# A fused vision block on one core: new instruction orders from the third normalisation on, squares on three engines, and an addition that leaves two accumulator banks by three engines

**Profile.** How to read it: one execution, slowest core, us unless ns; L and a number is a source line. 1 busy time by engine, 2 the same in 40 slices (tenths; PEclk the granted TensorE clock), 3 DMA queues, 4 the chain that set the end, 5 groups by cost and what they waited for, 6 DMA issues and landing times.

```text
span 207.5 us, 3486 instructions
## 1 busy us (share of the span) xinstructions
PE 181.6 (87%) x1265; PEld 76.4 (37%) x1265; DVE 141.2 (68%) x311; ACT 110.7 (53%) x183; POOL 75.5 (36%) x105
## 2 busy tenths in 40 slices
PE   6986679869999899999999889799889999999880
PEld 4324632234254222222245568352233454332220
DVE  2468888769658848888976885856356257574852
ACT  2198848404787966453027676736675555555000
POOL 8480097620870130414553297673304500000000
PEclk9999655587999999999999996999999999999999
DMA  5629338000000000000000000000000000202022
GB/s 163 173 54 134 52 108 329 0 0 3 0 0 5 0 3 0 0 0 3 0 0 5 0 0 3 0 0 3 2 0 0 3 0 5 49 0 52 0 54 51
DMA packets 5761, 6.50 MB, mean 31 GB/s; under 512 B 2008, under 2 KB 5368, under 8 KB 5616
## 3 DMA queue, kind: packets, MB, share of 16 engines
q1 hardware_dynamic: 5024, 5.62, 10.5%
q10 hardware_dynamic: 720, 0.66, 1.4%
HBM read 4.01 MB, written 1.05 MB: 24 GB/s over the span
## 4 chain that ended last, share of the span: by engine, by line
PE 58%; DVE 20%; ACT 8%; issue 6%; POOL 4%; DMA 2%; DVEq 0%; SPq 0%; ACTq 0%
PE ps L722 7%; PE ps L382 6%; PE ps L893 5%; PE ps L673 5%; PE ps L940 5%; PE ps L927 5%; PE ps L589 3%; PE ps L367 3%; PE ps L570 2%; ACT hidden_of_all_tokens L392 2%; DVE hidden_of_all_tokens L1296 2%; ACT hidden_of_all_tokens L1103 2%; PE ps L853 2%; PE ps L692 2%; DMA x_resid<-in_x 2%
## 5 line engine op out<-in xcount | busy, mean ns | idle before, releaser
L1705 DVE SCALAR_TENSOR_TENSOR gated_x<-ps,bn_shift_negated,hidden_of_all_tokens 128x512 f32<-128x512 f32 x32 | 22.5, 745 | 16.2 <-PE ps L930 16.0
L1201 ACT ACTIVATE hidden_of_all_tokens<-ps,bn_shift,bn_scale 128x512 f32<-128x512 f32 x32 | 23.1, 773 | 14.0 <-PE ps L893 14.0
L1103 ACT ACTIVATE hidden_of_all_tokens<-ps,weights 128x512 f32<-128x512 f32 x32 | 19.9, 685 | 9.1 <-PE ps L673 8.9
L1557 DVE TENSOR_TENSOR hidden_of_all_tokens<-hidden_of_all_tokens,ps 128x512 f32<-128x512 f32 x32 | 20.5, 682 | 5.8 <-PE ps L692 5.7
L386 POOL TENSOR_TENSOR hidden_of_all_tokens<-hidden_of_all_tokens 128x512 f32<-128x512 f32 x16 | 18.1, 1149 | 15.9 <-DVE hidden_of_all_tokens L404 12.1
L392 ACT ACTIVATE hidden_of_all_tokens<-ps,weights 128x512 f32<-128x512 f32 x16 | 10.9, 683 | 23.8 <-PE ps L382 23.1
L411 DVE TENSOR_TENSOR x_normed<-hidden_of_all_tokens 128x512 f32<-128x512 f32 x16 | 12.5, 782 | 12.6 <-ACT hidden_of_all_tokens L394 12.4
L893 PE MATMUL ps<-x_normed,weights 64*64 64x512 f32 x128 | 20.8, 598 | 0.3 <-ACT hidden_of_all_tokens L1201 0.2
L382 PE MATMUL ps<-hidden_of_all_tokens,weights 128*128 128x512 f32 x32 | 16.9, 624 | 2.3 <-POOL hidden_of_all_tokens L386 1.3
L940 PE MATMUL ps<-gated_x,weights 64*64 64x512 f32 x32 | 16.5, 595 | 2.0 <-DVE x_resid L1713 1.4
L673 PE MATMUL ps<-x_normed,weights 64*64 64x512 f32 x128 | 17.4, 612 | 1.0 <-ACT hidden_of_all_tokens L1103 1.0
(11 more groups left out here) (289 smaller groups left out, 383.9 us busy)
## 6 DMA issues: line engine op xcount, KB each, us to landing
weights<-in_weights SPq DMA_DIRECT2D x1, 2087.5 KB, 8.1
out_x<-x_resid SPq DMA_DIRECT2D x8, 128.0 KB, 2.4
hidden_of_all_tokens<-hidden_of_all_tokens SPq DMA_DIRECT2D x7, 128.0 KB, 3.7
x_resid<-in_x ACTq DMA_DIRECT2D x4, 128.0 KB, 3.5
x_resid<-in_x SPq DMA_DIRECT2D x4, 128.0 KB, 3.7
weights<-in_weights SPq DMA_DIRECT2D x1, 419.0 KB, 6.1
taps_shifted<-taps_padded SPq DMA_DIRECT2D x9, 18.1 KB
weights<-in_weights SPq DMA_DIRECT2D x1, 130.0 KB, 2.3
```

Source lines behind the costliest of these rows:

```text
L1103: act.activation(HID[:, cols(t)], tile_of(t, Z_BANK), ACT.Gelu, bias=w("b1", cols=slice(p, p + 1))).then_inc(gelu_done, 1)
L1201: act.activation(h1_tile(t), tile_of(t, Z1_BANK), ACT.Relu, bias=bn_c[:, p:p + 1], scale=bn_a[:, p:p + 1]).then_inc(h1_ready, 1)
L1557: dve.tensor_tensor(HID[:, cols(t)], HID[:, cols(t)], cb, ALU.mult).then_inc(hs_ready, 1)
L1705: dve.scalar_tensor_tensor(HW[:, t % PAIRS].rearrange("p (b n) -> p b n", n=N), tile_of(t, Z2_BANK).rearrange("p (b n) -> p b n", n=N), ne ...
```

**Starting point.**

| What | Value |
|---|---|
| median of three runs | 209.35 us (208.19 to 209.94) |
| the profiled execution | 209.46 us, span 207.5 us |
| PE busy | 181.6 us (87%) |
| DVE, ACT, POOL busy | 141.2, 110.7, 75.5 us |
| share of the chain of waits | PE 58%, DVE 20%, ACT 8%, issue 6%, POOL 4%, DMA 2% |
| third normalisation to its last scaling | about 104 to 115 us |
| attention | about 113 to 141 us |
| fourth normalisation | about 133 to 151 us |
| router | about 149 to 159 us |
| dense FFN to the last addition | about 147 to 204 us |

**Task.**

```
x = x + gated_conv(ln_c(x))             # block 1: sigmoid gates, a 0.85 quantile of |x| per image
t = tokens(x)
t = t + moe(ln_t(t))                    # block 2: 8 experts, top 2, gelu
x = x + attention(ln_c(x))              # block 3: 8 heads of 16 channels
t = t + dense_ffn(ln_t(t))              # block 4: 8 experts, all of them, mixed by a softmax

# attention                             # dense_ffn
k = softmax(k over pixels)              feat = mean(x over the batch)
q = softmax(q over a head's 16)         w = softmax(feat @ Wr + br)       # per pixel, 8 experts
context = k^T v      per image          h = relu(bn1(x @ W1[e] + b1[e]))
out = q context, all heads              h = relu(bn2(h @ W2[e] + b2[e]))
return Wo out + bo                      y = h @ Wo[e] + bo[e];  return sum_e w[e] * y
```

**Modification.** It touches everything from the third normalisation (n = 2) on. The orders of PE, ACT, DVE and POOL are written anew. In short:

- The squares of quarters (n, q) = (2,0), (2,1), (2,3), (3,2) are taken by ACT straight out of PSUM (DVE's copy of that quarter waits for it), that of (3,3) by DVE; (2,2), (3,0), (3,1) stay on POOL. The logarithm and the exponential are two functions now, with other work between them.
- The two weight products leave n = 2: `middle_scale_spread` comes after `attend(0)`, `router_bias` after `queries_back(7)`.
- `queries(0)` follows the centring of quarter 3, ahead of the later variances; query maxima come ahead of key maxima; POOL's order is no longer a strict alternation.
- `UPS_AHEAD` is 3; `keep_clock` of the router goes; FW's first tile is DVE's, the other three ACT's, and each scaling of the first four steps waits for its own tile alone; `f_down(0)` comes after up(3).
- The addition of a quarter: DVE adds bank 4, ACT copies bank 5 to a buffer (HALF), POOL adds HALF; in the last quarter DVE adds both. The next quarter's first down waits for DVE's addition and ACT's copy. The last two mids both stand ahead of down(13), in banks 0 and 1.

```diff
-UPS_AHEAD = 5
+UPS_AHEAD = 3
...
+        HALF = REL[:, N:]
...
-            return 3 if n == 3 else 2 + q % 2
+            return (3, 3, 3, 7)[q] if n == 3 else 2 + q % 2
...
+        def ln_act_square(act, n, q):
+            act.wait_ge(xc_ready, 4 * n + q + 1)
+            if 4 * n + q:
+                act.wait_ge(sq_ready, 4 * n + q)
+            if n:
+                act.wait_ge(t_ready, 4 * n)
+            x, of = centered(n, q)
+            act.activation(of(SQ), x, ACT.Square).then_inc(sq_ready, 1)
...
+            if (n, q) in ACT_SQUARES:
+                dve.wait_ge(sq_ready, 4 * n + q + 1)
...
+        def ln_dve_square(dve, n, q):
...
+            dve.tensor_tensor(SQ[:, cols(q)], XC[:, cols(q)], XC[:, cols(q)], ALU.mult).then_inc(sq_ready, 1)
...
+        ACT_SQUARES = ((2, 0), (2, 1), (2, 3), (3, 2))
...
+        def middle_tile(t):
+
+            return PS[:, Z1_BANK[t % 2]] if t // 2 == STEPS - 1 else tile_of(t, Z2_BANK)
...
-            pe.matmul(PS[:, 6, 0:PAIRS * C], w("mean"), a2_diag[:, :, :].rearrange("p g c -> p (g c)"), start=True, stop=True).then_inc(a2_ready, 1)
...
+            def middle_scale_spread():
...
+                pe.matmul(PS[:, 0, 0:PAIRS * C], w("mean"), a2_diag[:, :, :].rearrange("p g c -> p (g c)"), start=True, stop=True).then_inc(a2_ready, 1)
...
+            def router_bias():
...
+                for p in range(PAIRS):
+                    last = pe.matmul(PS[0:E, 1, 0:P].rearrange("p (d c) -> p d c", d=HALVES), c2_rows[:, p],
+                                     pair("f_wo", p, C).unsqueeze(1).to_broadcast([P, HALVES, C]), start=p == 0, stop=p == PAIRS - 1)
+                last.then_inc(fbias_ready, 1)
...
+                if s == 1:
+                    pe.wait_ge(fb_out, 1)
...
-                if p == 0 and u:
-                    pe.wait_ge(x4_ready, 2 * u)
+                if s == 0:
+                    pe.wait_ge(fw_dve, 1)
+                    pe.wait_ge(fw_act, 3)
+                elif p == 0:
+                    pe.wait_ge(x4_ready, 2 * u - 1)
+                    pe.wait_ge(fw_act, 3 + u)
...
+            ln_pe_var(pe, 2, 0)
+            ln_pe_center_crossed(pe, 2)
+            ln_pe_var(pe, 2, 1)
+            ln_pe_center_crossed(pe, 3)
+            queries(0)
+            ln_pe_var(pe, 2, 2)
...
+            attend(0)
+            middle_scale_spread()
...
+            queries_back(7)
+            router_bias()
+            center3(1)
...
+            ln_pe_var(pe, 3, 2)
+            ln_pe_var(pe, 3, 3)
+            f_route(0)
+            f_up(0)
+            f_route(1)
+            f_route(2)
+            f_route(3)
+            f_up(1)
+            f_logits_turn()
             f_mid(0)
-            pe.wait_ge(t3_out, 1)
+            f_up(2)
+            f_weights_turn()
+            f_parts_turn()
+            f_bias_spread()
             f_weights_spread(0)
             f_weights_spread(1)
-            f_bias_spread()
+            f_up(3)
             f_weights_spread(2)
             f_weights_spread(3)
-            f_up(3)
+            f_mid(1)
+            f_down(0)
+            f_mid(2)
             f_up(4)
-            for s in range(STEPS):
+            f_down(1)
...
+            for s in range(2, STEPS):
                 if s + UPS_AHEAD < STEPS:
                     f_up(s + UPS_AHEAD)
-                if s + 1 < STEPS:
-                    if s == 0:
-                        pe.wait_ge(fb_out, 1)
+                if s < STEPS - 2:
                     f_mid(s + 1)
-                if s == 0:
-                    pe.wait_ge(fw_dve, 2)
-                    pe.wait_ge(fw_act, 2)
+                if s == STEPS - 3:
+                    f_mid(STEPS - 1)
                 f_down(s)
...
+            def f_half_out(u):
+                act.wait_ge(wo_done, PAIRS * (u + 1))
+                act.activation(HALF[:, cols(u)], PS[:, Y2_BANK[1]], ACT.Copy).then_inc(fw_act, 1)
...
+            f_h1(2, 0)
+            f_bias_out()
+            f_weights_out(1)
+            f_h1(2, 1)
+            f_weights_out(2)
+            f_weights_out(3)
+            f_h1(3, 0)
+            f_h1(3, 1)
+            f_h1(4, 0)
+            f_h1(4, 1)
+            for s in range(5, STEPS):
+                if s >= 7 and s % PAIRS == 3:
+                    f_half_out(s // PAIRS - 1)
                 f_h1(s)
...
+            F_WEIGHTS_OF = ((fw_dve, 1), (fw_act, 1), (fw_act, 2), (fw_act, 3))
+
+            def f_scale(s, half):
...
+                if s < PAIRS:
+                    dve.wait_ge(*F_WEIGHTS_OF[p])
+                dve.scalar_tensor_tensor(HW[:, t % PAIRS].rearrange("p (b n) -> p b n", n=N), middle_tile(t).rearrange("p (b n) -> p b n", n=N),
+                                         neg_c2[:, e:e + 1], FW[:, e].unsqueeze(1).to_broadcast([P, 2, N]), ALU.max, ALU.mult).then_inc(hw_ready, 1)
...
+            def f_add(u):
+                dve.wait_ge(wo_done, PAIRS * (u + 1))
+                dve.wait_ge(bias_added, 2 * u + 2)
+                if u:
+                    dve.wait_ge(x4_ready, 2 * u)
+                dve.tensor_tensor(X[:, cols(u)], PS[:, Y2_BANK[0]], X[:, cols(u)], ALU.add).then_inc(x4_ready, 1)
...
+            def f_add_last():
+                f_add(NQ - 1)
+                dve.wait_ge(x4_ready, 2 * NQ - 1)
+                dve.tensor_tensor(X[:, cols(NQ - 1)], PS[:, Y2_BANK[1]], X[:, cols(NQ - 1)], ALU.add).then_inc(x4_ready, 1)
...
+            f_weights_out(0)
+            f_scale(0, 0)
+            f_scale(0, 1)
+            f_scale(1, 0)
...
+            for s in range(3, STEPS):
+                f_scale(s, 0)
+                f_scale(s, 1)
+                if s % PAIRS == 0:
                     f_add(s // PAIRS - 1)
-            f_add(NQ - 1)
+            f_add_last()
...
-            for q in range(NQ):
-                ln_pool_square(pool, 2, q)
+            ln_pool_square(pool, 2, 2)
...
             queries_sub(0)
-            for i in range(1, BH):
-                queries_sub(i)
-                queries_norm(i - 1)
+            queries_sub(1)
+            queries_norm(0)
+            queries_sub(2)
+            queries_norm(1)
+            queries_sub(3)
+            queries_norm(2)
+            queries_sub(4)
+            queries_sub(5)
+            queries_norm(3)
+            queries_norm(4)
+            queries_sub(6)
+            queries_norm(5)
+            queries_sub(7)
+            queries_norm(6)
+            queries_norm(7)
             ln_pool_square(pool, 3, 0)
-            queries_norm(BH - 1)
...
-                ln_pool_square(pool, 3, u)
+            ln_pool_square(pool, 3, 1)
...
+            for u in range(NQ - 1):
+                pool.wait_ge(fw_act, 4 + u)
+                pool.wait_ge(x4_ready, 2 * u + 1)
+                pool.tensor_tensor(X[:, cols(u)], X[:, cols(u)], HALF[:, cols(u)], ALU.add).then_inc(x4_ready, 1)
```

552 lines of the change are left out of this document (299 added, 253 removed).

**Predicted.** POOL's passes were taken to bound the attention and PE the steady FFN. Gains of 3.8 up to the fourth normalisation's last scaling, 4.6 and 1.2, less 0.6 for handovers, took 209.46 to 200.5 us, range 196.8 to 206.0.

**Outcome.** Faster: a run takes 3.4% less time than it did.

The median went from 209.64 us (208.19 to 211.73; the three runs from before the change and a fourth) to 201.94 (201.37 to 203.18, four runs): ratio 0.966, 95% interval 0.959 to 0.974. The forecast was 200.5 within 196.8 to 206.0.

What follows compares the result with a forecast made beforehand.

Steps and rivals of the forecast that it cites:

- A: Third normalisation to POOL's first subtraction: weight products leave, squares go to ACT, queries follow at once; 4.2 us earlier.
- The squares' price: Third normalisation: one square on ACT out of PSUM was taken at 0.65 us, between 0.58 and 0.72.
- B: Attention, first subtraction to last division: passes stay 17.0 us, waits grow to 6.5; 23.5 us, giving back 0.3.
- The term on the mixing product: Attention: mixing product kept at 3.56 us rather than 1.8 at full clock; beside POOL's passes, freeing at most 0.5.
- C: Last division to the fourth normalisation's last scaling: weight products and PE work +1.9, squares about 1.9 back; 12.0 against 11.87.
- D: Last scaling to down(3)'s end: 15 groups 12.9, router products 2.7, softmax 1.4; 17.0 us, a gain of 4.6.
- E: down(3) to the last down: 32 groups, 27.5, seams close; 28.5 us against 29.7, a gain of 1.2.
- the tail: End of the dense FFN: the last two mids stand earlier, so about 1.0 us is lost there.
- F: Last down's end to the span's end: last two additions and transfer out stay, change 0.
- handovers: Between engines along the chain: up to 0.2 us on about 15 steps against 0.05 in the replay, +0.6.
- R1: Attention: its earlier start is eaten by ACT's strict order; about -6, 203.5 us; chance 0.20.
- R2: Router and FFN: PE's clock falls, each FFN step at 1.2 GHz costing 2.57 more; five give 213.3 us; chance 0.06.

Runs made afterwards that it cites:

- e5: Changed kernel with two neighbours swapped on ACT (exponential of quarter 1 before square of quarter 3) and two on DVE (scaling 1 before copy 3): 201.08 us.
- e6: Changed kernel with the two weight products put back into the third normalisation: 203.36 us.
- e3: Changed kernel with all eight squares of the third and fourth normalisation on POOL again: 203.10 us.
- e1: Changed kernel with the old orders from the third normalisation to the fourth's last scaling; router, dense FFN and additions stay new: 204.24 us.
- e9: e5 with ACT copying query tile 2 ahead of the values and DVE taking maximum 2 and sum 1 ahead of the keys' second half: 203.75 us.
- e12: e5 with the router's bias product moved from the fourth normalisation into PE's gap before the second keys' turn: 201.50 us.
- e2: Changed kernel with router, dense FFN and additions put back to the old orders; third to fourth normalisation stay new: 207.06 us.
- e7: Changed kernel with five ups ahead of the first down instead of three: 205.59 us.
- e4: Changed kernel with both PSUM banks of a quarter added by DVE again, the next quarter's first down waiting for both: 203.17 us.
- e10: e5 with the logits turned ahead of up(1) and the weights' turns ahead of up(2): 205.93 us.
- e11: e10 with two unread products put between mid(0) and the turn of the weights: 202.86 us.
- e8: Changed kernel with the two unread products put back between up(2) and the turn of the router's weights: 202.55 us.

**Why the prediction was right, step by step.**

**A, right in kind, 0.8 short.** 6.84 instead of 6.05. The squares' price was right (two in 1.28; 0.65 was taken). The step that failed is `queries(0)` following "at once" with its copy, with nothing else on ACT: ACT's order, printed above the prediction, has a third square ahead of the query copies, and the sum left out that it waits for POOL's square of quarter 2. That square took 1.57 beside a scaling, as 1.58 in the earlier trace rows. The Trainium skill, "SBUF — State Buffer", section "Who interferes with whom", has a DVE operation with two SBUF inputs and a GpSimd operation that reads SBUF lock each other out; the prediction weighed that for the subtractions and not for this square. The trace agrees again: 1.57 against 1.04 for the same pass alone. e5 shows the wait's price: 0.60 at the first subtraction, 0.57 at the end.

Where A's 3.4 us come from is not what the prediction had. It counted on the weight products leaving this stretch, and with the first one back in it (e6) the first subtraction did not move. It moved squares to ACT, and with all squares on POOL (e3) the first subtraction was earlier than here and 0.3 later than in e5. By elimination the gain lies in the order, with `queries(0)` and its copies and maxima ahead of the later quarters. No run tried that alone.

**B, a gain where a small loss was forecast.** 22.74 instead of 23.5. POOL's passes took 17.4 instead of 17.0, since a subtraction beside a scaling took 1.51; that is 0.45 of the up to 1.0 that the prediction left to its range. The waits were estimated at 6.5 and came to 5.3. The term on the mixing product failed openly: 3.56 was taken, 2.08 measured, with the clock at 1.00. e1 shows that the fall of the clock goes with the old attention orders; that PE's denser work is the cause was not tried apart, nor whether the shorter product gave anything. e9 shows that POOL's waits are not the whole bound: with two of them shortened the keys' chain took over.

**C, right in the sum; its two terms were both too large.** 12.13 for 12.0. The prediction put 1.9 more, for the weight products and other work of PE, against 1.9 back for the squares. Measured, both weight products together are 1.17 (e6), nearly all of it the router's bias, which alone is 1.16 (e12): behind the last division PE runs nearly without gaps, so that product is on the path. The squares are 0.77 (e3). That the errors cancel is luck.

**D, right in kind, 0.8 short.** 17.82 for 17.0. Of 17.82, fifteen groups are 12.9; router products and what PE waits for them are 4.9, and 4.1 was taken. What was lost before was named rightly: with the old orders D goes back up to 22.58 in e2, its clock at 1.00 there. With five ups ahead alone it is 22.90 in e7, but there the clock fell too.

**E, right.** 28.78 for 28.5; the seams are worth 1.19 (e4), the tail lost 1.3 where 1.0 was taken (seven groups behind the last up took 7.31 instead of 6.0). **F** was right.

**Sum.** -9.0 was forecast from block 2's end on, -8.34 measured. A and D missed by 0.8 each and E and C by 0.4 together; B gave 0.8 back, and 0.6 was covered by what had been added for handovers, at no place in particular. So the total is closer than its parts, and that is luck. The rest of the distance to the timed median is the part ahead of block 2's end, which nobody changed.

**Rivals.** R1 fell: the attention's earlier start was not eaten (41.71 to T3, 45.34 before). R2 did not come; the changed kernel's window over the router shows 1.00:

```profile
150.00:160.00 10.00, 9.78 (x82) 3.62 (x78) 6.23 (x19) 6.52 (x11) 4.97 (x8) 1.00 0.01 2
```

e7 and e10 show how near it lies: in both a gap of PE was followed by a clock at 0.54 to 0.59. But a gap alone does not tell: the changed kernel has PE busy for 0.83 of the 2 us from 120 on, less than in e7's window (1.38 of 2), and its clock stayed at 1.00 there and behind it. The Trainium skill, "TensorE: Matmul & The Clock Gate", in its section on the clock gate lets activity release the throttle; in e10 the clock came back with PE busy for 5.00 of every 5 us, which agrees.

**What to carry to other kernels.**

Where engines run fixed orders, cost a moved instruction by the gap it lands in: the router's bias was free in the keys' gap and cost 1.16 behind the last division. Look at everything that stands ahead of an instruction on its engine, and at what each of these waits for; A's 0.6 was lost there. Behind a gap on PE read the granted clock: it fell in e7 and e10 and not in the changed kernel. Unread products paid where it fell (e11) and only cost time where it did not (e8). Compare traces from the last common instruction on, not from the start.
